# Maxima on ScalarE's queue, and the second attention pass ordered behind tokens, values and projection

## Chip, core and metric

One core of a Trainium2 chip. The metric is the device time of one execution in microseconds (us). TensorE works by matrix multiplications, VectorE, ScalarE and GpSimd elementwise, SyncE issues DMAs.

## The reference

The program is one block of a vision tower on 8 images. It computes, with p a tensor of parameters:

```
h  = einsum('bhid,oi,od->bho', x, weighted_sum, weight)   # 8 x 512 x 256, contraction over 1024
h  = concat([cls_tok, h], axis=1)                          # 8 x 513 x 256
q, k, v = split(layernorm(h) @ w_qkv.T + b_qkv)            # 16 heads of 16
probs = softmax(einsum('bnhd,bngd->bnhg', q, k) / 16)      # for each token: 16 heads x 16 heads
att = einsum('bnhg,bngd->bnhd', probs, v)                  # then transposed to (b, h, n, d), read as rows of 256
h  = h + att_rows @ w_out.T + b_out
z  = layernorm(h); router softmax, the best 2 of 8 experts
h  = h + sum of the 2 experts' silu(z W_gate + b) * (z W_up + b) @ W_out, weighted
```

Attention is between the heads of one token, not between tokens. The transposition mixes tokens: the projection of a tile needs the attention of its whole image.

## The kernel before

There are three stages: `attend_stage` (embedding, attention, projection, routing), `expert_stage` and `combine_stage`. The change is in the first alone. It works on 33 tiles of 128 tokens: 32 of the images, and one of class tokens. Tiles go in pairs (`pair_of`), 17 of them, and each engine's program is written out as one loop over iterations i from -1 to 18 (on SyncE from -2). Engines meet by semaphores only, and each runs its own instructions strictly in the order in which they are written. Nothing is planned by costs: the order is what the loop bodies say.

In iteration i the work of several pairs stands side by side. Iteration i holds
- the attention of pair i (the first and the second pass, below),
- q, k and v of pair i + 1 (`early`),
- the embedding of pair i + 2 (`ahead`; `tokens`, line 797, 16 matmuls of line 804 for one tile),
- the projection of the two tiles 2(i - 3) and 2(i - 3) + 1, which are pair i - 2 (`atts`; `transpose_att`, line 695, `project`, line 808), once the attention of their image is there,
- the second norm and the router of the two tiles before those (`z2s`), in odd iterations from 5 on the routing of one image (`routed_in`), and in turns one eighth of the expert weights, which are split into two fp16 halves (`weight_size`, `weight_max`, `weight_scale`, `split_high`, `split_low`).

How the attention of a pair goes. q and k are put by DMA into stages qs1 and ks1 (`stack_high`, `stack_low`, lines 363 and 372; each of 6 DMAs), and ScalarE reorders each into qst and kst by one activation over 128 x 2048 (`reorder`, line 588). The heads' logits of 4 blocks of tokens are one burst, 8 bursts for a pair. In the *first pass* TensorE computes the logits of a burst (`logits`, line 722, matmul on line 734), and VectorE takes the negated maxima (`largest`, line 982, instruction on line 987). Behind the eighth burst TensorE turns the maxima (`turn_max`, line 740; I call this the turn), VectorE splits them into two fp16 rows mxs (`split_max`, lines 994 and 996), and four DMAs of 4 KB put these as additional rows into qst (`store_max`, line 378, here on SyncE). In the *second pass* TensorE computes the logits again, transposed and with the maxima subtracted (`keyed`, line 742, matmul on line 753), ScalarE takes the exponent of a burst (`exponent`, line 599, instruction on line 603), and TensorE multiplies by the values and sums (`values`, line 756, matmul on line 769). VectorE divides (`normalize`, line 1003), for each half of the bursts. The logits have two banks, `prob` has three buffers.

What waits for what around the change:
- `keyed` of burst 0 waits for the four DMAs of the maxima (line 745).
- `tokens` and the values of the second half share bank 0. So `tokens` of the second tile waits until ScalarE has copied the first (`copy_h`, line 595), and `values` of burst 4 for the copy of the second (line 762).
- `transpose_att` waits for the rows of the attention, which SyncE loads in odd iterations (`load_rows`, line 402) behind the stacks of the same iteration. `project` waits for ScalarE's `copy_attt` (line 566), and for VectorE's `residual` of the tile before (line 1020).
- `make_v` (line 790) computes the values of half a pair. VectorE copies them (`copy_v`), and SyncE sends them through DRAM (`store_v`, `load_v`).
- The maxima of the weight block are reduced on GpSimd (`weight_max`, line 518, instruction on line 520), behind `root2` (line 498) of the same iteration, which waits for the statistics of `residual`. VectorE waits for it in `weight_scale` (line 1105) of the next, odd iteration, between the second and the third burst of `largest`. ScalarE then scales the block (`split_high`, line 624).
- `router_exp` (line 618, instruction on line 622) waits on ScalarE for VectorE's `route` (line 1051).

In a full iteration before, TensorE's second pass is mixed: between the bursts of `keyed` and `values` stand `tokens` of the second tile (b 0 to 3), the first transpose and half of the values (b 4), a projection and the second transpose (b 5), the other half and the other projection (b 6), and `ranking` (b 7). ScalarE's exponents likewise have the two reorders and the copies between them.

Of the kernel before, what the change touches and what calls it, by code (L numbers as in the profile page):

```python
# [15 lines left out]
NH, HD = 16, 16  # L16
# [190 lines left out]
def attend_stage(nc, banks, kept, x_t, cls, tok_w, tok_ws, w_qkv, b_qkv, w_o, b_o, w_router, w_gu, h, att_dram,  # L207
# [9 lines left out]
    with ExitStack() as ctx:  # L217
# [137 lines left out]
        def _(sp):  # L355
# [22 lines left out]
            def store_max(g):  # L378
                sp.wait_ge(max_split, 2 * g + 2)
                for part in range(2):  # L380
                    for tau in range(2):
                        row = 4 * HD * tau + LROWS + part
                        load(qst[row:row + 1, g % 2, :, :].rearrange("a k m -> a (k m)"), mxs[tau * KB:(tau + 1) * KB, part, :], max_stored)

# [60 lines left out]
            for i in range(-2, LAST + 2):  # L445
# [9 lines left out]
                if 0 <= i < NG:  # L455
                    store_max(i)
# [101 lines left out]
        def _(act):  # L558
# [35 lines left out]

            def copy_h(n):
                act.wait_ge(tok_done, n + 1)
                act.activation(h[:, n, :], H_BANK[:, 0:C], ACT.Copy).then_inc(h_copied, 1)  # L597
# [33 lines left out]
            for i in range(-1, LAST + 2):  # L631
# [13 lines left out]
                for n in z2s:  # L645
                    copy_z2t(n)
                for n in ahead[0:1]:
# [15 lines left out]
                else:  # L663
                    exponent(i, todo[0])
                    exponent(i, todo[1])
                    if early:
                        reorder(i + 1, qs1, q_stacked, qst, q_ordered)
                    exponent(i, todo[2])
                    exponent(i, todo[3])
                    if early:  # L670
                        reorder(i + 1, ks1, k_stacked, kst, k_ordered)
                    exponent(i, todo[4])
                    for n in ahead[1:2]:
                        copy_h(n)
                    for n in atts[0:1]:
                        copy_attt(n)
                    exponent(i, todo[5])
                    for n in atts[1:]:
                        copy_attt(n)
                    exponent(i, todo[6])  # L680
                    for n in z2s:
                        row_copy(n)
                    exponent(i, todo[7])

        @block.tensor
        def _(pe):
# [162 lines left out]
            for i in range(-1, LAST + 2):  # L849
# [76 lines left out]
                else:  # L926
                    keyed(i, 0, todo[0])
                    for b in range(NB):
                        if b + 1 < NB:
                            keyed(i, b + 1, todo[b + 1])  # L930
                        if b < 4:
                            for n in ahead[1:2]:
                                tokens(n, 2 * b, 2 * b + 2)
                        if b == 4:
                            for n in atts[0:1]:
                                transpose_att(n)
                            if early:
                                make_v(i + 1, 0)
                        if b == 5:
# [618 lines left out]
```

## Time and profile before

| | us |
|---|---|
| median of 3 runs | 1251.87 |
| lowest and highest | 1251.08, 1264.15 |
| the profiled execution | 1252.29 |
| its span, from the first to the last instruction | 1250.0 |
| TensorE busy with matmuls in the span | 1006.4 (81%) |
| ScalarE, VectorE, GpSimd busy | 493.2, 472.4, 208.4 |
| mean granted clock of TensorE | 0.846 |

The time of the profiled execution is 2.3 us more than its span. Busy time is summed over instructions, which overlap by some hundredths of a us. A granted clock of 1.00 is the upper level of TensorE's clock, 0.50 the lower.

### The profile page before, as it was taken

To read this page: it belongs to the slowest core of one execution; us is meant where nothing else is said; L and a number is where in the kernel's file an instruction comes from. 1 tells how busy PE (TensorE), PEld (TensorE's weight loads), DVE (VectorE), ACT (ScalarE), POOL (GpSimd) and SP (SyncE) were. 2 spreads that over 40 slices of the span, in tenths; PEclk is the share of its full clock that TensorE was granted. 3 is DMA by queue.
4 is the path that set the end of the run, shared out by engine and by line. 5 is a ranking of instruction groups with operands and counts; after the bars stand their busy time and mean duration, and the time that the engine had idled before them with its cause. 6 is when DMAs were issued, how large, how long until landed. Compare 5 with 4: busy or idle time off the path is not lost. (4 is left out here: it accounts for less than half of the span.)

```text
span 1250.0 us, 20838 instructions
## 1 busy us (share of the span) xinstructions
PE 1006.4 (81%) x6430; PEld 806.6 (65%) x6431; DVE 472.4 (38%) x1251; ACT 493.2 (39%) x729; POOL 208.4 (17%) x303
## 2 busy tenths in 40 slices
PE   2768788897897888878988885249999999999940
PEld 1646666676576666656766663138888888888830
DVE  4244334443542552453444423303333333232316
ACT  0353543454354434525543421114444444444410
POOL 2000000112021030030030123212212122121210
PEclk9878878978887898698788665569999999999975
DMA  4434335324433362262142211266321111111119
GB/s 145 131 81 126 57 77 140 89 64 137 98 101 94 107 174 54 61 178 69 47 140 56 80 40 48 82 266 232 117 60 56 53 53 51 56 54 59 32 40 364
DMA packets 143543, 123.98 MB, mean 99 GB/s; under 512 B 82968, under 2 KB 118079, under 8 KB 140272
## 3 DMA queue, kind: packets, MB, share of 16 engines
q1 hardware_dynamic: 132256, 101.97, 29.0%
q0 software_dynamic: 6976, 16.89, 3.9%
q10 hardware_dynamic: 4240, 4.20, 1.0%
q8 instruction: 41, 0.67, 0.2%
q14 instruction: 30, 0.25, 0.1%
HBM read 68.72 MB, written 42.58 MB: 89 GB/s over the span
## 5 line engine op out<-in xcount | busy, mean ns | idle before, releaser
L1419 PE MATMUL bank<-zt,gu 128*128 128x256 f16 x640 | 175.2, 274 | 3.1 <-DMA down<-in_w_down 3.1
L1420 PE MATMUL bank<-zt,gu 128*128 128x256 f16 x640 | 175.2, 274 | 0.0
L1421 PE MATMUL bank<-zt,gu 128*128 128x256 f16 x640 | 175.1, 274 | 0.0
L804 PE MATMUL bank<-wtok,xs 128*128 128x256 f32 x512 | 170.9, 469 | 0.0
L769 PEld LDWEIGHTS bank<-vb,prob 128*128 128x128 f32 x1026 | 162.2, 232 | 13.3 <-issue 4.0
L769 PE MATMUL bank<-vb,prob 128*128 128x96 f32 x1026 | 164.1, 316 | 1.9 <-ACT prob L603 1.6
L1355 ACT ACTIVATE sg<-bank,bg,inv_scale 128x256 f32<-128x256 f32 x160 | 90.2, 564 | 178.6 <-PE bank L1421 150.3
L1430 PE MATMUL bank<-down,hid 128*128 x640 | 160.0, 383 | 0.0
L1397 DVE SCALAR_TENSOR_TENSOR hid<-bank,bu,sg 128x256 f32<-128x256 f32 x160 | 77.4, 484 | 217.4 <-ACT sg L1355 217.4
L1334 POOL DMA_INDIRECT expert_out<-yw,zg x80 | 78.9, 987 | 309.1 <-ACT yw L1363 297.0
L603 ACT ACTIVATE prob<-bank,att_scale 128x512 f32<-128x512 f32 (+1 forms) x129 | 86.6, 685 | 103.0 <-PE bank L753 103.0
L804 PEld LDWEIGHTS bank<-wtok,xs 128*128 128x128 f32 x512 | 105.9, 227 | 24.7 <-issue 7.1
L1430 PEld LDWEIGHTS bank<-down,hid 128*128 128x128 f32 x640 | 112.2, 190 | 11.5 <-issue 0.2
L753 PE MATMUL bank<-qst,kst 58*128 58x128 f16 x513 | 58.8, 254 | 63.0 <-DMA qst<-mxs 63.0
L987 DVE TENSOR_REDUCE nmx<-bank 128x4 f32<-128x512 f32 (+1 forms) x129 | 86.8, 684 | 56.5 <-PE bank L734 55.9
L753 PEld LDWEIGHTS bank<-qst,kst 58*128 58x128 f16 x513 | 35.8, 110 | 79.0 <-DMA qst<-mxs 67.2
L734 PE MATMUL bank<-kst,qst 56*128 56x128 f16 x513 | 55.8, 235 | 33.4 <-DVE nmx L987 20.3
L966 DVE BATCH_NORM_STATS2 stats<-h 128x6 f32<-128x256 f32 x33 | 13.8, 418 | 180.6 <-ACT h L597 177.6
L734 PEld LDWEIGHTS bank<-kst,qst 56*128 56x128 f16 x513 | 31.4, 100 | 74.9 <-DVE nmx L987 39.9
L494 POOL TENSOR_SCALAR rstd<-mv 128x1 f32<-128x1 f32 x33 | 7.7, 233 | 425.6 <-DVE mv L967 418.6
L513 POOL DMA_INDIRECT routed<-zx,slot x66 | 67.2, 1019 | 44.1 <-issue 24.3
L1420 PEld LDWEIGHTS bank<-zt,gu 128*128 x640 | 62.9, 98 | 15.1
(164 smaller groups left out, 1297.7 us busy)
## 6 DMA issues: line engine op xcount, KB each, us to landing
xs<-in_x_t SPq DMA_DIRECT2D x32, 512.0 KB, 7.4
zg<-routed SPq DMA_DIRECT2D x40, 258.0 KB, 2.6
gu_in<-in_w_gu SPq DMA_DIRECT2D x8, 1024.0 KB, 8.4
gu_halves<-gu SPq DMA_DIRECT2D x8, 1024.0 KB, 5.6
gu<-gu_halves SPq DMA_DIRECT2D x8, 1024.0 KB, 5.5
eo<-expert_out SPq DMA_DIRECT2D x8, 1024.0 KB, 14.4
qs<-hl SPq DMA_DIRECT2D x102, 64.0 KB
ks<-hl SPq DMA_DIRECT2D x102, 64.0 KB, 2.7
```

What stands on the lines that cost most here:

```text
L603: act.activation(prob[:, x % PR, :, :].rearrange("p j m -> p (j m)")[:, 0:cols], L_BANK[x % 2][:, 0:cols], ACT.Exp, scale=att_scale[:, :]) ...
L734: last = pe.matmul(L_BANK[x % 2][:, j * P:(j + 1) * P], qst[r, s, k % KB, :], kst[r, s, k % KB, :], start=True, stop=True)
L753: last = pe.matmul(L_BANK[x % 2][:, j * P:(j + 1) * P], kst[r, s, k % KB, :], qst[r, s, k % KB, :], start=True, stop=True)
L769: last = pe.matmul(dst, prob[:, x % PR, j, :], pair, start=True, stop=True)
L804: last = pe.matmul(H_BANK[:, 0:C], xs[:, n % XR, c * P:(c + 1) * P], wtok[:, c, :], start=c == 0, stop=c == XC - 1)
L987: dve.tensor_reduce(nmx[:, b * BLK:b * BLK + blocks], L_BANK[x % 2][:, 0:blocks * P].rearrange("p (j m) -> p j m", j=blocks), AX.X, ALU.ma ...
L1334: pool.indirect_dma_start(out=expert_out[:, :], out_offset=bass.IndirectOffsetOnAxis(ap=zg[:, s, t, ROW - 1:ROW].bitcast(U32), axis=0), in ...
L1355: act.activation(sg[:, c, :], GU_BANK[c][:, 0:TR], ACT.Silu, scale=inv_scale[:, bass.ds(e, 1)], bias=bg[:, bass.ds(e * MC + c, 1)]).then_i ...
L1419: pe.matmul(dst, hi, z_hi, start=k == 0, stop=False)
L1420: pe.matmul(dst, hi, z_lo, start=False, stop=False)
L1421: last = pe.matmul(dst, lo, z_hi, start=False, stop=k == KC - 1)
L1430: last = pe.matmul(Y_BANK[t][:, 0:C], hid[:, s % 2, c, t * P:(t + 1) * P], down[:, bass.ds(e * (MC * C) + c * C, C)], start=c == 0, stop=c ...
```

## The change

It does three things. `store_max` moves from SyncE's program to ScalarE's, where it stands behind the copies of z2t and ahead of the first `copy_h`. In full iterations TensorE does the second tile's `tokens`, both transposes, both halves of the values and both projections ahead of the second pass, in which only `ranking` is left (now behind burst 2); ScalarE does both reorders and all copies ahead of its eight exponents, with the two row copies behind the sixth. On VectorE `normalize(i, 0)` moves to the end of a full iteration.

```diff
--- before.py
+++ after.py
@@ -375,13 +375,6 @@
                     at_ = 4 * HD * tau + row
                     load(stage[at_:at_ + HD, :, :].rearrange("d m k -> d (m k)"), hl[:, t, 1, tau, :], stacked)
 
-            def store_max(g):
-                sp.wait_ge(max_split, 2 * g + 2)
-                for part in range(2):
-                    for tau in range(2):
-                        row = 4 * HD * tau + LROWS + part
-                        load(qst[row:row + 1, g % 2, :, :].rearrange("a k m -> a (k m)"), mxs[tau * KB:(tau + 1) * KB, part, :], max_stored)
-
             def store_v(g, v):
                 sp.wait_ge(v_copied, 2 * g + v + 1)
                 load(vd[g % 2, :, v].rearrange("g c d -> c g d"), vs[:, v, :].rearrange("p (g d) -> p g d", g=NH), v_stored)
@@ -452,8 +445,6 @@
                     stack_high(i + 1, 0, qs1, q_high, q_stacked, q_ordered, (0, HD))
                     stack_low(i + 1, 0, qs1, q_split, q_stacked, 2 * HD)
                     stack_high(i + 1, 1, ks1, k_high, k_stacked, k_ordered, (0, 2 * HD))
-                if 0 <= i < NG:
-                    store_max(i)
                 if 0 <= i + 1 < NG:
                     stack_low(i + 1, 1, ks1, k_split, k_stacked, HD)
                 if i >= 3 and i % 2 and (b := (i - 3) // 2) < B:
@@ -592,6 +583,14 @@
                 act.wait_ge(stacked, 16 * 6 * (g + 1))
                 act.activation(dst[:, g % 2, :, :], stage[:, :, :].rearrange("p m k -> p k m"), ACT.Copy).then_inc(ordered, 1)
 
+            def store_max(g):
+                act.wait_ge(max_split, 2 * g + 2)
+                for part in range(2):
+                    for tau in range(2):
+                        row = 4 * HD * tau + LROWS + part
+                        act.dma_start(qst[row:row + 1, g % 2, :, :].rearrange("a k m -> a (k m)"),
+                                      mxs[tau * KB:(tau + 1) * KB, part, :]).then_inc(max_stored, 16)
+
             def copy_h(n):
                 act.wait_ge(tok_done, n + 1)
                 act.activation(h[:, n, :], H_BANK[:, 0:C], ACT.Copy).then_inc(h_copied, 1)
@@ -644,6 +643,8 @@
                     row_high(n)
                 for n in z2s:
                     copy_z2t(n)
+                if todo:
+                    store_max(i)
                 for n in ahead[0:1]:
                     copy_h(n)
                 for g in routed_in(i):
@@ -661,26 +662,19 @@
                     for n in z2s:
                         row_copy(n)
                 else:
-                    exponent(i, todo[0])
-                    exponent(i, todo[1])
                     if early:
                         reorder(i + 1, qs1, q_stacked, qst, q_ordered)
-                    exponent(i, todo[2])
-                    exponent(i, todo[3])
+                    for n in ahead[1:2]:
+                        copy_h(n)
+                    for n in atts:
+                        copy_attt(n)
                     if early:
                         reorder(i + 1, ks1, k_stacked, kst, k_ordered)
-                    exponent(i, todo[4])
-                    for n in ahead[1:2]:
-                        copy_h(n)
-                    for n in atts[0:1]:
-                        copy_attt(n)
-                    exponent(i, todo[5])
-                    for n in atts[1:]:
-                        copy_attt(n)
-                    exponent(i, todo[6])
-                    for n in z2s:
-                        row_copy(n)
-                    exponent(i, todo[7])
+                    for b, x in enumerate(todo):
+                        exponent(i, x)
+                        if b == 5:
+                            for n in z2s:
+                                row_copy(n)
 
         @block.tensor
         def _(pe):
@@ -924,29 +918,25 @@
                     for g in routed_in(i):
                         ranking(g)
                 else:
+                    for n in ahead[1:2]:
+                        tokens(n, 0, XC)
+                    for n in atts[0:1]:
+                        transpose_att(n)
+                    if early:
+                        make_v(i + 1, 0)
+                    for n in atts[0:1]:
+                        project(n, k_now, rl_now)
+                    for n in atts[1:]:
+                        transpose_att(n)
+                    if early:
+                        make_v(i + 1, 1)
+                    for n in atts[1:]:
+                        project(n, k_now, rl_now)
                     keyed(i, 0, todo[0])
                     for b in range(NB):
                         if b + 1 < NB:
                             keyed(i, b + 1, todo[b + 1])
-                        if b < 4:
-                            for n in ahead[1:2]:
-                                tokens(n, 2 * b, 2 * b + 2)
-                        if b == 4:
-                            for n in atts[0:1]:
-                                transpose_att(n)
-                            if early:
-                                make_v(i + 1, 0)
-                        if b == 5:
-                            for n in atts[0:1]:
-                                project(n, k_now, rl_now)
-                            for n in atts[1:]:
-                                transpose_att(n)
-                        if b == 6:
-                            if early:
-                                make_v(i + 1, 1)
-                            for n in atts[1:]:
-                                project(n, k_now, rl_now)
-                        if b == 7:
+                        if b == 2:
                             for g in routed_in(i):
                                 ranking(g)
                         values(i, b, todo[b])
@@ -1217,7 +1207,6 @@
                 else:
                     for n in ahead[1:2]:
                         layer_stats(n)
-                    normalize(i, 0)
                     if early:
                         copy_v(i + 1, 0)
                     for n in ahead[1:2]:
@@ -1230,6 +1219,8 @@
                         residual(n)
                 for g in routed_in(i) if i <= LAST else []:
                     slots_of(g)
+                if len(todo) == NB:
+                    normalize(i, 0)
 
             dve.wait_ge(rank_read, B + 1)
             dve.tensor_copy(pad_at[:, :], count[0:1, :]).then_inc(pad_at_done, 1)
```

## Rows read from the trace of the kernel before

**Rows 1.** windows: us, busy (count) by engine, clock, DMA share, GB/s; attention stage

```profile
60.00:760.00 700.00, 588.14 (x3374) 451.73 (x3372) 298.05 (x835) 307.81 (x407) 97.97 (x172) 0.82 0.36 94
```

**Rows 2.** who waited for whom: us in total, times, longest us

```profile
PE bank L753 <- DMA qst<-mxs: 63.0, 17, 8.9
...
DVE gmax L1107 <- POOL gmax L520: 23.7, 7, 4.1
```

**Rows 3.** windows from turn to turn, cycles from iterations 4 to 14 (even)

```profile
376.80:425.70 48.90, 39.34 (x217) 30.04 (x216) 17.80 (x44) 20.44 (x27) 3.54 (x9) 0.79 0.39 98
...
sum 284.40, PE 226.69 PEld 172.37 DVE 106.67 ACT 123.12 POOL 21.50; mean PE 37.78 PEld 28.73 DVE 17.78 ACT 20.52 POOL 3.58
```

**Rows 4.** windows from turn to turn, cycles from iterations 3 to 13 (odd)

```profile
425.70:461.70 36.00, 33.09 (x225) 25.13 (x224) 20.80 (x67) 18.67 (x27) 11.23 (x16) 1.00 0.41 117
...
sum 239.10, PE 220.78 PEld 171.26 DVE 120.39 ACT 112.48 POOL 59.33; mean PE 36.80 PEld 28.54 DVE 20.06 ACT 18.75 POOL 9.89
```

**Rows 5.** windows from the turns of iterations 1, 2, 15 and 16

```profile
sum 138.50, PE 116.88 PEld 92.46 DVE 53.29 ACT 57.18 POOL 15.24; mean PE 29.22 PEld 23.11 DVE 13.32 ACT 14.29 POOL 3.81
```

**Rows 6.** TensorE's timeline, iterations 7 and 8; columns: start, us, instruction [idle before it]

```profile
341.62 0.62 PE L753 MATMUL bank<-qst,kst 58*128 58x128 f16 x8 [1.50 <-DMA qst<-mxs]
...
385.74 1.03 PE L753 MATMUL bank<-qst,kst 58*128 58x128 f16 x8 [5.92 <-DMA qst<-mxs]
...
388.57 1.86 PE L769 MATMUL bank<-vb,prob 128*128 128x96 f32 x8
...
416.95 0.39 PE L734 MATMUL bank<-kst,qst 56*128 56x128 f16 x4 [2.67 <-DVE nmx L987]
```

**Rows 7.** TensorE's timeline, iteration 9

```profile
427.66 1.13 PE L829 MATMUL bank<-wr,z2t 128*128 128x128 f32 x8 [0.62 <-DVE hl L979]
430.25 0.62 PE L753 MATMUL bank<-qst,kst 58*128 58x128 f16 x8 [1.46 <-DMA qst<-mxs]
...
433.16 1.13 PE L804 MATMUL bank<-wtok,xs 128*128 128x256 f32 x4
434.12 1.03 PE L769 MATMUL bank<-vb,prob 128*128 128x96 f32 x8
435.08 0.39 PE L753 MATMUL bank<-qst,kst 58*128 58x128 f16 x4
435.41 1.13 PE L804 MATMUL bank<-wtok,xs 128*128 128x256 f32 x4
```

**Rows 8.** windows of first passes: iteration 3; sum of iterations 5 to 15

```profile
149.30:160.10 10.80, 10.42 (x63) 6.74 (x63) 7.54 (x18) 4.34 (x7) 0.38 (x1) 1.00 0.75 195
...
sum 101.40, PE 80.55 PEld 50.87 DVE 48.17 ACT 31.61 POOL 3.36; mean PE 13.43 PEld 8.48 DVE 8.03 ACT 5.27 POOL 0.56
```

**Rows 9.** GpSimd's timeline at the end of iteration 8

```profile
414.84 0.38 POOL L520 PARTITION_ALL_REDUCE gmax<-gmax  x1 [5.78 <-issue]
```

**Rows 10.** SyncE's timeline, iteration 9

```profile
426.62 2.45 SPq L357 DMA_DIRECT2D qst<-mxs  x4
...
430.45 0.53 SPq L357 DMA_DIRECT2D rows<-att_dram  x1
```

**Rows 11.** groups by line and form; busy us, mean ns, idle before them

```profile
L603 ACT ACTIVATE prob<-bank,att_scale 128x512 f32<-128x512 f32 x128 | 86.3, 687 | 102.3 <-PE bank L753 102.3
...
L593 ACT ACTIVATE qst<-qs 128x2048 f16<-128x2048 f16 x17 | 66.9, 3935 | 0.0
...
L597 ACT ACTIVATE h<-bank 128x256 f32<-128x256 f32 x32 | 12.4, 388 | 32.5 <-PE bank L804 32.1
```

**Rows 12.** ScalarE's timeline, iteration 9

```profile
430.85 0.23 ACT L622 ACTIVATE ex<-below 128x32 f32<-128x32 f32 x1 [3.38 <-DVE below L1058]
```

**Rows 13.** windows behind the gaps of 1.50 and 2.67 us

```profile
343.60:353.70 10.10, 10.10 (x43) 8.28 (x42) 3.18 (x9) 8.53 (x4) 0.00 (x0) 0.50 0.12 43
...
418.70:425.30 6.60, 6.60 (x22) 4.36 (x22) 3.45 (x6) 2.09 (x7) 0.00 (x0) 0.50 0.32 81
```

**Rows 14.** DMA issues: size, median us from issue to landing

```profile
rows<-att_dram SPq DMA_DIRECT2D x8, 512.0 KB, 3.7
```

## The prediction

> **What bounds the kernel now.** I read four views: busy time by stage, the waits of all engines, busy time from one turning of the maxima to the next, and single stretches of the timeline. In the windows by stage the attention stage holds 700 of the 1250 us, TensorE is busy for 588 of them, and the granted clock there is 0.82 of full [rows 1]. So the stage is TensorE's, but with some 110 us of gaps and with much of its work at the lower of its two clock levels (1.2 instead of 2.4 GHz). A gap costs twice: by its own length, and by the low clock behind it. Nothing that the diff touches runs in the expert stage, which I leave at its time.
>
> In the waits, the longest of TensorE is the one before line 753, for the rows of maxima to arrive in qst: 63.0 us in 17 waits. Beside it VectorE waits 23.7 us for GpSimd's line 520, in 7 [rows 2].
>
> I cut the stage at each turning of the maxima (line 740). One such cycle is the second pass of iteration i and the first pass of i + 1. The six cycles that begin in iterations 4 to 14, even, sum to 284.4 us, 47.4 each; the six that begin in 3 to 13, odd, to 239.1, 39.9 each [rows 3, 4]. The other four (1, 2, 15 and the rest of 16) sum to 138.5 [rows 5]. The reader is to see that the even ones are 7.5 us longer, for two reasons. First, the maxima arrive later there (gap before line 753 of 5.92 us in iteration 8, 1.46 in iteration 9 [rows 6, 7]). Second, the first pass that follows them, in an odd iteration, stalls: those of iterations 5 to 15 take 101.4 us, 16.9 each, where that of iteration 3 takes 10.8 [rows 8]. The cause is a chain. GpSimd takes the maximum of a weight block (line 520) only behind both second roots, which wait for the last residual, which today comes at the end of the second pass; it then needs 5.78 us more before the instruction starts, at 414.84 [rows 9]. VectorE stands at line 1107 for it, and behind that stand the maxima of blocks 2 to 7.
>
> **The change part by part.** *The stall of the first pass goes.* The residuals move ahead of the second pass. The last one is done some 10 us earlier than now, the line-520 instruction with it, and VectorE finds its result ready at the start of the next iteration. Iteration 3 shows what the pass takes then: 10.8 to 11.0. Gain: 16.9 - 11.0 = 5.9 us, six times, 35 us, including the low clock that the stall brings.
>
> *The gap before line 753 is filled.* Now nothing is done between route and the arrival. Afterwards tokens (16 matmuls of line 804), two transposes, two halves of the values and two projections stand there. I lay out one iteration at the high clock from the turn at 0, with the pieces of iteration 9, whose turn is at 425.70 and whose cycle ran at clock 1.00 throughout [rows 4, 7].
> Route ends at 3.1. The maxima are split at 0.95 (SyncE's first issue of them is at 426.62). The four issues take 2.45 us on SyncE [rows 10]. On ScalarE no row shows them. They could cost nothing, if the sequencer alone were held and copy_h came late anyway, or the 2.45 us, and twice that if ScalarE has to stop for each; I take 2.45, the nearest row. Four of them end at 3.4, copy_h (0.39) at 3.85. Tokens cannot start before it, as the bank is shared: a new gap of 0.8 us. Then 4 x 0.95 = 3.7 for tokens, to 7.6; a transpose 0.3 and the first half of the values 0.95, to 8.85.
> Even iteration: ScalarE reorders q from 3.85 to 7.8 (3.94 each [rows 11]), copies h and the first transposed tile by 8.55, so that projection 0 runs at once (a bias matmul and four of the size of line 804's, 1.15, to 10.0), transpose 0.3, values 0.95, projection 1 to 12.5, and two bursts of line 753 (0.33 each from start to start, 435.08 to 435.41) to 13.2. The second tile is copied by 10.8, the reorder of k ends at 14.75, and only then the first exponent (0.69) comes: 15.45. TensorE stands for 2.3 us. The maxima have long landed; even today's latest, 8.9 us behind the turn in iteration 8 (385.74 less 376.80 [rows 3, 6]), would be in time.
> Odd iteration (from 5): line 622 waits for VectorE's ranking, 3.38 us behind copy_h [rows 12], and everything of ScalarE's slips behind it, to 7.5. Reorder of q to 11.4, copies to 12.2. TensorE stands from 8.85 to 12.25 for projection 0, a gap of 3.4 us. Projection 1 ends at 15.8, the reorder of k at 18.0, the first exponent at 18.7: another gap of 2.2 us.
>
> *The second pass alone.* Eight bursts of line 769 at 0.96 from start to start and six of line 753 at 0.33 (8 x 0.96 + 6 x 0.33 = 9.7 us). One round is 1.29 us of TensorE against 0.69 of ScalarE, which then has nothing else but two row copies, and VectorE almost nothing, so TensorE bounds it and no exponent is late. The reorders, however, lose their cover: today they lie between exponents that TensorE doesn't need yet. That is the price of 2.2 to 2.3 us above.
> The pass ends at 15.5 + 9.7 = 25.2 (even) and 18.75 + 9.7 = 28.45 (odd); with 11.0 for the first pass a cycle at the high clock is 36.2 and 39.5.
>
> *The clock.* A gap brings it down: the one of 1.50 us in iteration 7 was followed by 10.1 us at 0.50, the one of 2.67 at 416.95 by 6.6 us at 0.50, while that of 1.46 in iteration 9 brought nothing [rows 6, 7, 13]. So I charge one fall per cycle, behind the long gap. Where TensorE bounds, a burst of line 769 keeps it busy for 1.86 us at the low level (388.57) and 1.03 at the high one (434.12) [rows 6, 7], so 10 us of it do the work of 5.5: 4.5 us more. Even: 40.6. Odd: the fall comes at the gap before projection 0 and lies partly under the reorder of k, which then no longer makes a gap; I get 31 + 11 = 42.
>
> *The rest.* normalize(i, 0) moves behind the residuals; its reader is one iteration later, so nothing. ranking at burst 2 makes slots earlier, nothing. SyncE loses four issues, 2.45 us, and is late nowhere for it: the last part of ks goes out that much earlier, and the rows of the attention, at 430.45 now (4.8 behind the turn), at 2.3 to 3.0. The latter matters, as odd iterations now need those rows at 7.6. Their landing takes 3.7 us [rows 14], so 6.7: in time, with 0.9 to spare.
>
> **Sum.** Even cycles: 6 x (40.6 - 47.4) = -41. Odd: 6 x (42 - 39.9) = +13. The other four I leave: 1 and 2 have no attention tiles and come out at 33.5 plus a fall, 38, as today; 15 and 16 have little or nothing ahead and run at the low clock already. Together -28 us. Against the profiled execution's 1252.3 (0.4 above the median of the runs) that is 1224 us. About 1% is what the measurement can tell from no change.
>
> **The rivals.** (A) *The clock stays up.* For: several gaps are short. Against: 2.67 us was enough, and here every cycle has at least one of 2.3 to 3.4. Then cycles are 36.2 and 39.5: 6 x (-11.2) + 6 x (-0.4) = -70, and iterations 1 and 2 give 2 x 4: 1174 us.
> The Trainium skill (TensorE: Matmul & The Clock Gate, Part 1: The HAM clock gate) says the half rate returns only after at least one of the monitor's windows has gone by idle; taken strictly it speaks for this rival, and the trace disagrees so far, since the gap of 1.50 us was followed by 10.1 us at half rate.
> (B) *Slower: two falls per cycle.* The new gaps (0.8 behind route, then one before projection 0, then one before the first exponent) are spread over the cycle, so a second fall can follow as the first ends. For: today the even cycles run at 0.79, that is at the low level for about 20 us of 49, in the same conditions. A cycle at the high clock is 37.9 on average, today's is 43.6; at 0.44 us lost for each us at the low level the two are equal from 13 us low per cycle. At 15 it is 44.5, +0.9 x 12 = +11: 1263 us; at 17, 1274. From 13 us on the change loses.
> (C) *The cover is missed more.* The stall of the first pass goes as forecast, but the start of the second pass is later still by 1 to 2 us: rows of attention land behind 7.6, ScalarE pays more for its four issues, or the reorder of k waits for its DMA. Price: 16 cycles x 1 = 16 us: 1240 us. For: the rows have only 0.9 us to spare, and their landing stood behind nothing until now. Against: SyncE is less loaded than before.
> (D) *The change does nothing*, because the first pass still stalls: GpSimd's 5.78 us would have to follow something else than the residual. Then 1224 + 35 = 1259. Against: the instruction follows the second root in time, and in iteration 3, with no residual before it, the first pass does not stall.
>
> **How the numbers follow.** Forecast 0.50, A 0.12, B 0.13, C 0.20, D 0.05. The time is that of the forecast, 1224. The range leaves out the best of A and the worst of B: 1190 to 1262. Faster by over 1% (under 1239.5): the forecast but for its tail, 0.45, A 0.12 and under half of C 0.09: 0.66. Slower by over 1%: half of B and of D and a little more, 0.11. Within: 0.23.
>
> **What would show it.** In the profile after: line 753 no longer waits for the DMA; VectorE no longer waits for GpSimd's reduction at line 1107's operation; first passes of odd iterations take 11 us. TensorE waits before the first line 769 of each pass for the exponent, 2 to 2.5 us, and before the projection's bias matmul (line 814 today) for the copy of the transposed tile, some 3 us in odd iterations only. The clock of the stage is about 0.85 to 0.88. I am wrong if a whole new wait stands before the transposes (rows), if the even cycles don't fall below 43, or if the odd ones exceed 45.

## The result, and the profile after

The changed kernel is slower: 1283.56 us median against 1251.47, a ratio of 1.031 (95% interval 1.021 to 1.041). The ratio is that of the means of the fast runs, and one run of the kernel before, 1264.15 us, counts as slow. The forecast was 1224, with a range of 1190 to 1262, and a chance of 0.11 for slower.

The windows from turn to turn, of the changed kernel, cut as [rows 3] (cycles from iterations 4 to 14) are:

```profile
393.00:439.90 46.90, 43.16 (x217) 32.94 (x216) 18.18 (x44) 21.17 (x27) 3.55 (x9) 0.75 0.26 65
...
sum 287.80, PE 264.34 PEld 200.99 DVE 108.87 ACT 127.00 POOL 21.29; mean PE 44.06 PEld 33.50 DVE 18.14 ACT 21.17 POOL 3.55
```

Those cut as [rows 4] (from 3 to 13), and then the other four, as [rows 5]:

```profile
353.00:393.00 40.00, 34.48 (x224) 26.06 (x223) 20.91 (x67) 19.19 (x27) 11.18 (x16) 0.96 0.48 150
...
sum 250.60, PE 218.32 PEld 164.74 DVE 121.37 ACT 113.97 POOL 59.25; mean PE 36.39 PEld 27.46 DVE 20.23 ACT 19.00 POOL 9.88
...
sum 151.20, PE 130.30 PEld 100.93 DVE 53.49 ACT 58.00 POOL 14.80; mean PE 32.57 PEld 25.23 DVE 13.37 ACT 14.50 POOL 3.70
```

Against before the even cycles lost 3.4 us (287.8 for 284.4), the odd ones 11.5 and the others 12.7; 3.8 more lie ahead of iteration 1. Of the 11.5 the cycle of iteration 3 alone makes 6.1 (48.3 for 42.2). In the even cycles nearly the same number of us is made otherwise. TensorE is busy for 264 us of the 288, where it was for 227 of 284, with the same instructions. It does not wait more, it works more slowly.

Line numbers differ a little between the kernels: in the changed one `keyed` is L747, `values` L763, `exponent` L602, `tokens` L798, `copy_h` L596, and the bias matmul of `project` L808. Its waits (us in total, times, longest) answer to [rows 2]:

```profile
PE bank L763 <- ACT prob L602: 25.8, 17, 2.2
...
PE bank L798 <- ACT h L596: 20.6, 15, 2.9
PE bank L808 <- issue: 14.5, 7, 2.7
```

The 63.0 us for the maxima are gone, and so is VectorE's wait for GpSimd's reduction. New are the three that the prediction named: for the first exponent, for copy_h, and before the bias matmul of a projection. Together they are 61 us. Here is TensorE's timeline in iteration 8, turn at 393.03 (start, us, instruction, idle before it; xN counts records, and each fp32 matmul of 128x128 by 128x256 makes two, so the x16 of a tile's tokens are 8 matmuls):

```profile
396.98 3.69 PE L798 MATMUL bank<-wtok,xs 128*128 128x256 f32 x16 [0.89 <-ACT h L596]
...
405.32 0.62 PE L747 MATMUL bank<-qst,kst 58*128 58x128 f16 x8
408.18 1.10 PE L763 MATMUL bank<-vb,prob 128*128 128x96 f32 x8 [2.24 <-ACT prob L602]
409.21 0.39 PE L747 MATMUL bank<-qst,kst 58*128 58x128 f16 x4
409.54 1.73 PE L763 MATMUL bank<-vb,prob 128*128 128x96 f32 x8
411.20 0.60 PE L747 MATMUL bank<-qst,kst 58*128 58x128 f16 x4
411.73 2.02 PE L763 MATMUL bank<-vb,prob 128*128 128x96 f32 x8
```

The reader is to see a gap of 2.24 us, one burst of values (1.10 us) and one of logits (0.39) at the high clock, and from 409.9 on every burst at nearly twice its time. The gap has this length, 2.23 or 2.24 us, in each even iteration from 4 on. What the low level then holds is in the windows of the same kernel (us, busy by engine, clock):

```profile
410.00:433.70 23.70, 23.67 (x105) 18.50 (x105) 5.89 (x17) 8.41 (x13) 0.38 (x1) 0.50 0.23 71
365.60:368.80 3.20, 3.20 (x9) 2.04 (x8) 1.78 (x5) 2.48 (x2) 1.18 (x3) 0.50 0.41 46
```

The first holds the rest of the second pass and more than half of the next first pass: 23.7 us. Over the six even cycles the low level lasts 24 to 31 us each, 27 on average.

The second is from iteration 7, an odd one. There the fall comes behind the gap before projection 0:

```profile
364.42 0.27 PE L808 MATMUL bank<-bo_parts,ones 3*128 3x256 bf16 x1 [2.70 <-issue]
```

So it meets a projection, a transpose and half of the values instead of a pass of bursts. In the odd cycles from 5 on the low level lasts 3.4 to 6.8 us, and the values behind it run at 1.00.

### The profile page after: what moved, and what is told of

The parts are those of the page before. It is cut to its first block and busy times, and to the rows that moved or that the text cites. A ratio compares the mean times of both kernels' runs of the same rounds, so it can differ in the third digit from the quotient of the medians.

```text
span 1281.7 us, 20838 instructions
## 1 busy us (share of the span) xinstructions
PE 1058.5 (83%) x6430; PEld 839.0 (65%) x6431; DVE 475.9 (37%) x1251; ACT 499.5 (39%) x729; POOL 207.3 (16%) x303
## 5 line engine op out<-in xcount | busy, mean ns | idle before, releaser
L763 PE MATMUL bank<-vb,prob 128*128 128x96 f32 x1026 | 204.4, 367 | 25.8 <-ACT prob L602 25.8
L763 PEld LDWEIGHTS bank<-vb,prob 128*128 128x128 f32 x1026 | 181.7, 268 | 42.8 <-issue 39.1
L798 PE MATMUL bank<-wtok,xs 128*128 128x256 f32 x512 | 131.6, 398 | 20.6 <-ACT h L596 20.6
L602 ACT ACTIVATE prob<-bank,att_scale 128x512 f32<-128x512 f32 (+1 forms) x129 | 86.4, 683 | 123.2 <-PE bank L747 123.2
L798 PEld LDWEIGHTS bank<-wtok,xs 128*128 128x128 f32 x512 | 94.7, 196 | 38.0 <-issue 23.8
L1000 DVE RECIPROCAL rc<-bank 128x16 f32<-128x16 f32 (+1 forms) x33 | 8.4, 255 | 218.8 <-PE bank L763 218.8
L504 POOL DMA_INDIRECT routed<-zx,slot x66 | 66.2, 1003 | 89.7 <-ACT zx L615 71.3
L728 PEld LDWEIGHTS bank<-kst,qst 56*128 56x128 f16 x513 | 34.0, 106 | 60.6 <-issue 39.8
L1411 PEld LDWEIGHTS bank<-zt,gu 128*128 x640 | 63.0, 98 | 15.1
L728 PE MATMUL bank<-kst,qst 56*128 56x128 f16 x513 | 60.0, 249 | 14.8 <-ACT kst L584 13.0
L1410 PEld LDWEIGHTS bank<-zt,gu 128*128 x640 | 63.0, 98 | 14.0 <-issue 5.3
L1412 PEld LDWEIGHTS bank<-zt,gu 128*128 x640 | 63.0, 98 | 7.6
```

Of the source, the lines that this page charges most:

```text
L602: act.activation(prob[:, x % PR, :, :].rearrange("p j m -> p (j m)")[:, 0:cols], L_BANK[x % 2][:, 0:cols], ACT.Exp, scale=att_scale[:, :]) ...
L728: last = pe.matmul(L_BANK[x % 2][:, j * P:(j + 1) * P], qst[r, s, k % KB, :], kst[r, s, k % KB, :], start=True, stop=True)
L763: last = pe.matmul(dst, prob[:, x % PR, j, :], pair, start=True, stop=True)
L798: last = pe.matmul(H_BANK[:, 0:C], xs[:, n % XR, c * P:(c + 1) * P], wtok[:, c, :], start=c == 0, stop=c == XC - 1)
L1410: pe.matmul(dst, hi, z_hi, start=k == 0, stop=False)
L1411: pe.matmul(dst, hi, z_lo, start=False, stop=False)
```

## The experiments

All ratios are against the kernel before, run beside it on the same chip. Theory: the fall of the clock behind the new gap of the even iterations is the loss. Rivals: ScalarE's queue; a second pass that cannot hold the high clock by itself.

### 1. The queue alone, and the order alone

```diff
+                if todo:
+                    store_max(i)
```

> The kernel before with one part of the change: the maxima's four DMAs issued by ScalarE ahead of the first copy of h, nothing reordered. Theory (the loss is TensorE's low clock in a second pass that stands alone, and the queue is harmless): the maxima land sooner in even iterations, the gap before the first matmul of the second pass falls from 6 to 9 us towards 3, and the time is 1225 to 1250 us. Rival (ScalarE pays for the issues and the copy of h is late, which is what made the change slower): 1265 us or more.

Measured: 1257.5 us, ratio 1.005 (1.000 to 1.009). Neither theory's number. The queue by itself is worth nothing, because it does not bring the maxima in sooner: this kernel's ScalarE issues them 0.9 to 3.8 us behind the turn in iteration 6, and TensorE's first matmul on them comes at 9.2 us, where the kernel before had 9.5. Over all iterations TensorE waits 67.2 us for them, before 63.0. ScalarE's timeline there, turn at 289.7, and from TensorE's the first matmul on the maxima:

```profile
290.59 2.83 ACTq L591 DMA_DIRECT2D qst<-mxs  x4
293.47 0.38 ACT L596 ACTIVATE h<-bank 128x256 f32<-128x256 f32 x1 [2.90 <-issue]
...
298.86 1.03 PE L754 MATMUL bank<-qst,kst 58*128 58x128 f16 x8 [6.12 <-DMA qst<-mxs]
```

It costs little too: in the changed kernel the four issues take 2.44 us, for 2.45 forecast.

The other half is the changed kernel with the maxima left on SyncE.

> The changed kernel with the maxima's DMAs back on SyncE, so the reordering alone. Theory (low clock in the second pass): the maxima land by 10 us behind the turn, before they are needed at 12, and the time stays at that of the changed kernel, 1275 to 1290 us, with even cycles of 47 to 49 us and the low level through the second pass. Rival (ScalarE's queue is the cause): back near 1250 us.

Its four runs lie from 1285 to 1320 us, too far apart for a ratio, so its size is not settled. What they do say is that the order alone is nowhere near 1250, which the rival wanted.

### 2. The gap filled

Four matmuls more per full iteration, in `values` of burst 0, ahead of its wait for the exponent; what they compute is overwritten:

```diff
+                if b == 0 and g > 0:
+                    for c in range(4):
+                        pe.matmul(PV_BANK[0][:, 0:C], wtok[:, c, 0:P], wtok[:, c, :], start=True, stop=True)
                 pe.wait_ge(exp_done, x + 1)
```

> The changed kernel with four more 128x128 by 128x256 fp32 matmuls per full iteration in the gap between the second burst of logits and the first of values; their result is overwritten. They take 1.9 us of the 2.13 us for which TensorE stands there. Theory (the gap brings the clock down, and the pass alone then cannot bring it up again): no fall there, the clock stays up, even cycles go from 48 to 36 to 38 us and the time to about 1200 us (1185 to 1225). Rival (a second pass that stands alone cannot hold the high level, gap or not): within 10 us of 1283 us.

Measured: 1181.8 us, ratio 0.945 (0.938 to 0.952). More work, and 102 us less than the changed kernel; 70 of them are in the six even cycles (218 us for 288). TensorE's timeline in iteration 8 (L759 are the four added matmuls, x8; the values are L766 here), and the window of that cycle:

```profile
363.27 1.99 PE L759 MATMUL bank<-wtok 128*128 128x256 f32 x8
365.50 1.13 PE L766 MATMUL bank<-vb,prob 128*128 128x96 f32 x8 [0.24 <-ACT prob L602]
366.56 0.39 PE L747 MATMUL bank<-qst,kst 58*128 58x128 f16 x4
366.89 1.13 PE L766 MATMUL bank<-vb,prob 128*128 128x96 f32 x8
```

```profile
350.40:386.90 36.50, 34.41 (x224) 26.24 (x223) 17.88 (x44) 20.96 (x27) 3.54 (x9) 1.00 0.33 78
```

The first values come at the same moment as without them (15.1 us behind the turn in both), so the matmuls cost nothing there: with them the gap of 2.24 us is 0.24. The clock stays at 1.00 and the cycle takes 36.5 us, where the prediction had 36.2 for the high clock. The theory holds. The rival, that a pass alone cannot hold the level, falls. The gap of 2.70 us before projection 0 in the odd iterations is left open here; the clock fell behind it in iterations 5, 9 and 13 (3.4 to 6.8 us low) and not in 7 and 11, where in the changed kernel it fell in all five. So the length of a gap alone does not settle whether the clock falls.

With 2 matmuls instead of 4, half of the gap stays:

> The kernel with the filled gap, with 2 matmuls in it instead of 4, so that about 1.2 us of the 2.13 us stay open. Theory (the fall needs the whole gap): no fall in even cycles, 1175 to 1195 us, as with 4. Rival (any gap there will do): over 1230 us, with even cycles of 44 us or more.

Measured: 1191.3 us, 0.946 (0.936 to 0.956). In the profiled run the gap of 1.1 us was harmless in four of the six even cycles (36.5 us each) and brought a fall of 20.5 us in two, iterations 8 and 14. Most of the one in iteration 8:

```profile
364.00:384.00 20.00, 19.97 (x92) 15.95 (x92) 4.91 (x15) 6.42 (x10) 0.38 (x1) 0.50 0.17 45
```

So with half a gap the clock falls sometimes: neither statement as written.

### 3. Why the low level lasts so long

First one more such matmul in each burst from 1 to 7 of the changed kernel's second pass, its gap left in; then two in each burst from 0 to 3.

```diff
+                        if b:
+                            pe.matmul(T2_BANK[:, 0:C], wtok[:, b, 0:P], wtok[:, b, :], start=True, stop=True)
                         values(i, b, todo[b])
```

> The changed kernel with one more such matmul between the bursts of the second pass (7 per full iteration, result unused), and the gap ahead of it left as it is. Theory (behind the gap it is the thin work of a pass alone that leaves the clock low; denser work brings it up): the fall stays, but in even cycles the low level lasts 10 to 17 us instead of 24 to 31. The time stays near 1283, as the added 3.4 us per iteration takes what the clock gives back. Rival (the low level lasts as long whatever the pass holds): 24 to 31 us low per even cycle and 1310 us or more.

> The changed kernel, its gap left in, with two extra fp32 matmuls in each of the first four bursts of the second pass, the places and sizes that the second tile's tokens had in the kernel before (result unused). One extra matmul per burst left the low level at 24 us. Theory (what is between the bursts decides how soon the clock comes back): with the old filling it comes back in 10 to 14 us, as in the kernel before. Rival (the length of the low level is set by something else, such as the length or place of the gap): 20 us or more low in the even cycles.

The first took 1368.9 us (one run), with 24 us low in five of the six even cycles and 20.5 in the last: the rival's numbers. In two odd cycles (7 and 11) it was low for 27 us too. Its window in iteration 6, all of it second pass:

```profile
348.40:372.10 23.70, 23.66 (x99) 20.23 (x100) 0.68 (x2) 5.64 (x9) 0.38 (x1) 0.50 0.05 12
```

The second took 1225.9 us (one run) and no even cycle from iteration 4 on fell at all. That was a mistake of mine: the two in burst 0 stand in the gap and fill half of it, so it repeats the test of the gap and says nothing of the return. The third puts two in bursts 1 to 4.

```diff
+                        if 1 <= b < 5:
+                            for c in (2 * b - 2, 2 * b - 1):
+                                pe.matmul(T2_BANK[:, 0:C], wtok[:, c, 0:P], wtok[:, c, :], start=True, stop=True)
                         values(i, b, todo[b])
```

> The changed kernel with two extra matmuls in each of the bursts 1 to 4 of the second pass, none in burst 0: the run before had two in burst 0, which filled half of the gap, so the clock never fell and it could not tell what brings it back. Here the gap of 2.1 us stays whole and the clock falls behind it. Theory (with two matmuls of this size per burst, as the tokens were in the kernel before, the clock is back in 10 to 14 us): even cycles with 10 to 17 us low, some 1280 us in all. Rival (once low, it stays low to the end of the pass whatever is in it): 20 us or more low, 1330 us or more.

Measured: 1272.0 us (one run). Windows of iteration 6:

```profile
319.90:329.90 10.00, 10.00 (x40) 8.40 (x39) 0.00 (x0) 1.59 (x3) 0.38 (x1) 0.50 0.09 26
330.10:349.20 19.10, 18.71 (x130) 14.16 (x129) 8.85 (x22) 9.11 (x16) 0.00 (x0) 1.00 0.35 100
```

The gap is whole (2.24 us in iteration 6), the clock falls behind it, and it is back after 3.4 to 10.2 us in each even cycle from 4 on. So what lies between the bursts decides how long the low level lasts. With bursts alone it was 24 us and more, with one large matmul between them 20.5 to 24; with two, the filling that the tokens gave the kernel before, 10.2 or less. This kernel does some 4 us of extra matmuls per iteration and is about 12 us faster than the changed one, as far as single runs tell. The change took away, with the tokens, what brought the clock back.

### 4. What the two gains were worth alone

The kernel before, with GpSimd's reduction (`weight_max`) ahead of all that needs a residual. My first place for it was wrong, behind the root of the second embedded tile:

> The kernel before with one line moved: GpSimd reduces the maximum of a weight block ahead of the second roots instead of behind them, so that it needs no residual. Theory (the stall of the first passes of odd iterations is worth what the prediction gave it): VectorE no longer waits at the masking of the maximum, these passes fall from 17 to 11 us, and the time by about 35 us, to 1205 to 1228. Rival (the stall only hides another wait): less than 12 us faster.

1264.4 us, 1.007 (1.003 to 1.012). GpSimd's timeline at the end of its iteration 8 shows two things:

```profile
402.40 0.22 POOL L494 TENSOR_SCALAR rstd<-mv 128x1 f32<-128x1 f32 x1 [18.90 <-DVE mv L967]
...
409.62 0.38 POOL L520 PARTITION_ALL_REDUCE gmax<-gmax  x1 [6.34 <-issue]
417.09 0.25 POOL L502 TENSOR_SCALAR rstd<-mv 128x1 f32<-128x1 f32 x1 [7.10 <-issue]
```

That root comes late as well, and GpSimd stands for 6.3 us ahead of the reduction and again for 7.1 behind it. VectorE no longer waits for the reduction (0.2 us in all), but now for `root2` (L504), which comes behind it:

```profile
418.06 0.41 DVE L1037 TENSOR_SCALAR z<-h,mv,rstd 128x256 f32<-128x256 f32 x1 [5.87 <-POOL rstd L504]
```

Put between the roots of the two tiles:

```diff
-                for n in pair_of(i + 2):
-                    root(n)
-                for n in att_tiles(i):
-                    root2(n)
+                for n in pair_of(i + 2)[0:1]:
+                    root(n)
                 if i >= 0 and i % 2 == 0 and (e := i // 2) < E:
                     weight_max(e)
+                for n in pair_of(i + 2)[1:2]:
+                    root(n)
+                for n in att_tiles(i):
+                    root2(n)
```

> The kernel before with GpSimd's reduction of the weight block's maximum between the roots of the first and the second embedded tile, where it waits for nothing late. In the earlier run it stood behind the root of the second tile, which comes only some 22 us behind the turn, so the reduction came no sooner, and the 7.1 us that GpSimd takes behind it held up the second roots. Theory (the stall of the first passes is worth what the prediction gave it): they fall from 17 to 11 us, the time to 1205 to 1228 us. Rival (with the stall gone another wait takes its place): less than 12 us faster.

1226.3 us, 0.975 (0.965 to 0.986), which is 31 us of 1252 (18 to 44 by the interval), from a few moved lines. The first passes of iterations 5 to 13 take 11.0 us; here that of iteration 9:

```profile
399.00:410.00 11.00, 10.62 (x66) 6.99 (x65) 8.11 (x20) 5.33 (x10) 0.26 (x1) 1.00 0.66 198
```

The prediction's term of 35 us lies within this.

The other gain is the wait for the maxima. The kernel before, with unused matmuls in that wait:

```diff
+                    for c in range(4 if i % 2 else 12):
+                        pe.matmul(T2_BANK[:, 0:C], wtok[:, c % 8, 0:P], wtok[:, c % 8, :], start=True, stop=True)
                     keyed(i, 0, todo[0])
```

> The kernel before with extra fp32 matmuls of 128x128 by 128x256 between route and the second pass, where TensorE waits for the maxima: 4 in odd and 12 in even iterations (1.9 and 5.8 us at the high clock), their result unused. Theory (what those waits cost is mostly the low clock behind them): no fall behind them, cycles from odd iterations near 36 us as iteration 9 has them, the even ones near 46 since the stall of the first pass stays; 1210 to 1240 us. Rival (the wait itself is the cost): within 10 us of the kernel before.

1224.2 us, 0.977 (0.972 to 0.983). The maxima come no sooner, only the clock stays up, and that is 2.3% of the time. Cycles from odd iterations take 36.0 to 36.2 us from iteration 5 on, instead of 39.4 on average. It is the clock's part of the wait; what the wait itself is worth was not measured alone.

### 5. Orders that keep both

Tokens and reorders back in the pass, both halves of the values and the projections ahead of it. VectorE's order follows: it copies both halves of the values and takes the residuals ahead of the embedded tile's norm. This is the changed kernel with, on TensorE,

```diff
-                    for n in ahead[1:2]:
-                        tokens(n, 0, XC)
...
+                    if early:
+                        make_v(i + 1, 0)
+                        make_v(i + 1, 1)
+                    for n in atts:
+                        transpose_att(n)
+                        project(n, k_now, rl_now)
...
+                        if b < 4:
+                            for n in ahead[1:2]:
+                                tokens(n, 2 * b, 2 * b + 2)
```

> The changed kernel with the tokens of the second tile and both reorders of ScalarE put back between the bursts of the second pass; both halves of the values and both projections stay ahead of it, and the maxima on ScalarE's queue. Theory (what the change won, residuals early and the maxima's landing covered, is kept, and a pass with tokens in it brings the clock up again): cycles of 34 to 39 us and 1170 to 1215 us. Rival (the work ahead of the pass costs as much as it covers, since rows of the attention land 7 us behind the turn): odd cycles stay at 40 us and the time at 1230 us or more.

1366.8 us, 1.093 (1.083 to 1.103): far off. TensorE's waits show why:

```profile
PE bank L789 <- DVE vs L987: 95.1, 15, 8.2
```

The second half of the values may not start before VectorE has copied the first out of the same bank, and VectorE comes to that only behind its norms, its routing and the weight block. In the changed kernel the tokens stood there first and covered it. I had moved the work without looking at what it waited for.

Next the gaps themselves, without added work: VectorE, idle in the second pass, reorders k; ScalarE takes the router's exponential behind the reorder of q; VectorE splits the weights and computes the routing weights behind the residuals.

```diff
-                    if early:
-                        reorder(i + 1, ks1, k_stacked, kst, k_ordered)
...
+                dve.tensor_copy(kst[:, g % 2, :, :], ks1[:, :, :].rearrange("p m k -> p k m")).then_inc(k_ordered, 1)
```

> The changed kernel without added matmuls, but without its gap: VectorE reorders k behind the residuals instead of ScalarE ahead of the exponents, ScalarE does the router's exponential behind the reorder of q, and VectorE splits the weights and computes the routing weights behind the residuals. Theory (both gaps of TensorE, before projection 0 and before the first exponent, are ScalarE's serial work, and with them goes the fall of the clock): cycles of 33 to 37 us and 1110 to 1165 us. Rival (VectorE becomes the bound or the clock falls in the pass anyway): 1180 us or more.

1151.7 us, 0.918 (0.913 to 0.923). From iteration 4 on most even cycles take 35.0 us and the odd ones 35.5, mostly at clock 1.00. The same with the maxima on SyncE, and then with SyncE's load of the attention's rows ahead of the maxima instead of behind the low half of k:

```diff
+                if i >= 3 and i % 2 and (b := (i - 3) // 2) < B:
+                    load_rows(b)
                 if 0 <= i < NG:
                     store_max(i)
                 if 0 <= i + 1 < NG:
                     stack_low(i + 1, 1, ks1, k_split, k_stacked, HD)
-                if i >= 3 and i % 2 and (b := (i - 3) // 2) < B:
-                    load_rows(b)
```

> The fastest kernel so far (VectorE reorders k, 1152 us) with the maxima's DMAs on SyncE. Theory (the queue hardly counts; what it changes is the gap of 0.8 us behind route, in which ScalarE issues, against a landing that may come as late as 9 us behind the turn, before it is needed at 12): 1135 to 1160 us. Rival (ScalarE's queue is a real part of the gain): 1170 us or more.

> The kernel with VectorE's reorder of k and the maxima on SyncE, where odd iterations stood 3.1 us for the rows of the attention; here SyncE loads these rows ahead of the maxima and of the low half of k instead of behind them. Theory (on SyncE the only late thing is those rows): the gap of 3.1 us in odd iterations goes, their cycles fall from 39 to 34 to 35 us, even ones stay at 34, and the time is 1120 to 1150 us. Rival (the maxima, now issued later, or the stack of k become the late thing): 1160 us or more.

The first: 1174.1 us, 0.936 (0.928 to 0.944). Even cycles fall to 33.9, since copy_h is no longer held by the issues, but odd ones take 39 to 40. Its waits name it:

```profile
PE bank L699 <- DMA rows<-att_dram: 28.5, 8, 6.5
```

With the rows loaded first: 1142.8 us, 0.910 (0.903 to 0.918), the fastest, though its interval overlaps that of the run with the maxima on ScalarE (0.913 to 0.923). Windows of its cycles from 8 and 9:

```profile
340.10:374.00 33.90, 32.28 (x217) 24.74 (x216) 19.79 (x45) 17.29 (x26) 5.23 (x9) 1.00 0.34 82
374.00:408.20 34.20, 32.59 (x224) 25.07 (x223) 22.70 (x68) 15.50 (x26) 13.16 (x16) 1.00 0.58 182
```

So ScalarE's queue was of use only because the rows then left SyncE sooner, and the order on SyncE does that without holding ScalarE.

## Why the prediction was wrong

*What TensorE waits for* came out nearly step by step. Route to tokens: 0.89 us of gap for 0.8. First bursts of the second pass: 12.3 us behind the turn for 12.5 (even). First values: 15.1 for 15.5, behind 2.24 us of gap for 2.3. Odd iterations: 2.70 us before projection 0 for 3.4, first values at 18.2 for 18.75. A cycle at the high clock: 36.5 (with the gap filled) for 36.2 in even iterations. In odd ones the nearest rows are 40.0 with 3.4 us low, and 39.8 at 1.00 throughout in the kernel with the gap filled, for 39.5.

*The two gains* came. The stall of the first pass was rightly sized (31 us measured, 35 forecast). The wait for the maxima, which had no term of its own in the sum, is gone from the list.

*The step that failed* is the term of the clock: one fall per cycle, and "10 us of it do the work of 5.5: 4.5 us more". I took the length of a fall from rows of the kernel before [rows 13]. In those rows the fall ends in a second pass with tokens between its bursts, or in a first pass with projections of q and k. In the even cycles of the changed kernel it begins in a pass of bursts alone. There it lasts 27 us on average instead of 10, and costs 11.5 us per even cycle (48.0 less 36.5) instead of 4.5. That is 0.42 us per us low, where I had 0.44: the price was right and the amount was not. Six even cycles at 7.4 us more than forecast (48.0 for 40.6) make 44 us. The four other stretches, where I expected no change, add 12.7: iteration 1, for one, was low for 27 us of its cycle. 44 + 13 of the 60 us between 1224 and 1284 are these.

The sum of the odd cycles, 250.6 us for 6 x 42 = 252, agrees by luck. In five of them the fall lasted 3.4 to 6.8 us instead of 10, since it met the projections, and they took 40.0 to 41.1 us. The sixth, of iteration 3, has no such gap before a projection. There the clock fell twice, for 6.8 us behind a gap of 2.93 before tokens and for 20.5 us behind one of 2.23 before the first values, and the cycle took 48.3 us.

One reading of the rows was off without harm: the latest maxima of the kernel before were usable 10.1 us behind the turn, in iteration 10, not 8.9, and still ahead of their need at 12.3.

The prediction named its own signs of being wrong, and one of them is there: the even cycles did not fall below 43. Nor did the first passes of odd iterations take 11 us, as the low level reaches into them (some 14 us in iteration 9), and the clock of the stage is 0.79, not 0.85 to 0.88.

*The rivals.* (B) had the right side. By its sum the change loses from 13 us low per cycle on, and the twelve cycles measured are low for 17.9 on average (27 in the even ones, 8.5 in the odd). But its mechanism was another: two falls in turn behind the new gaps, where in each even cycle one long fall happened. That even cycles of before were low for some 20 us of 49 (17 on average over the six) stood in the prediction itself, and I gave this rival 0.13. (A), the clock staying up, is what the filled gap shows: 1181.8 for 1174. The changed kernel itself was not so: 2.2 us of gap was enough in every even iteration from 4 on. By this, the rule of the Trainium skill (TensorE: Matmul & The Clock Gate, Part 1: The HAM clock gate) that the prediction set beside (A), taken strictly, does not describe this trace. (C) hardly happened: the rows of the attention were waited for twice, 5.8 us in all. With the maxima back on SyncE, in the first kernel of that kind in experiment 5, it was 28.5. (D) did not: VectorE's wait for the reduction is gone.

## What to carry to other kernels

When an order is changed so that one kind of work stands alone, ask what that work does for TensorE's clock, not only what it waits for: price a fall by the work behind it, from a row in which the same work stands behind it. A gap of 2 us ahead of such a stretch can cost five times its length (here 11.5 us for 2.24), and it is cheaper to fill it, even with matmuls that nobody reads, or to give the serial work ahead of it to an engine that is idle then. Before moving work ahead, list for each piece what its own engine order makes it wait for, banks that are read included.

## What the runs showed of the hardware

- With TensorE busy for 23.67 of 23.70 us the granted clock stayed at 0.50. The Trainium skill (TensorE: Matmul & The Clock Gate, Part 1: The HAM clock gate) says that the full rate comes back once TensorE has been busy; this trace disagrees where the busy work is these bursts, for 15 us of the 23.7 (the clock came back only 8.6 us into the first pass behind them), and agrees where two 128x128 by 128x256 matmuls more stand between them (back after at most 10.2 us).
- GpSimd stands some 6 us (5.78 in [rows 9], 6.34 in experiment 4) ahead of each partition reduction of a weight block, whatever was ready, and 7.1 us behind it where other work followed. The Trainium skill (GPSIMD Engine Reference, 2.1 Instruction dispatch) has some 6 us for loading the code of a routine at its first call, with nothing in the profile to show for it. That agrees in size; that it is the cause here was not tested.
- Four 4 KB DMAs on ScalarE's own queue, issued 0.9 to 3.8 us behind the turn, were usable hardly earlier than from SyncE's (9.2 us behind it, for 9.5) in an iteration in whose first 4.3 us the DMA queues moved 342 GB/s.
